# First node stage of a graph network merged into the message stage behind it

## What was changed

`nodes_attention` as a stage is gone. The attention stage now also stores, for every edge group, the gathered x rows and the normalized rows h of both ends, in the order of the edges, to two arrays in HBM (0.5 MB each a group). Message stage 1 gathers rows of `agg0` (130 columns) in place of x1 (131 columns), loads the kept x and h in order, and works out x1 and its layer norm for the 1024 edge ends of the group itself. Beside it, in the same loop, each step makes two of the 98 node groups with the operations of the old node stage, and stores x1 for the gated stage. Message stage 2 becomes a function of its own with unchanged operations.

```diff
-X1 = D + 3
+X1 = D + 2
...
+            def keep(g, s):
+                sp.wait_ge(h_ready, g + 1)
+                sp.sem_inc(sc.ticks, 1)
+                sp.dma_start(block_of(ends_x, g), x_ends[:, s, :, :].rearrange("p j d -> p (j d)")
+                             ).then_inc(x_kept[s], 16)
+                sp.dma_start(block_of(ends_h, g), h[:, s, :, :].rearrange("p j d -> p (j d)")
+                             ).then_inc(h_kept[s], 16)
+
...
+                if past(g, 1):
+                    keep(g - 1, 1 - s)
...
+                pool.wait_ge(x_kept[s], 16 * k)
...
+                    act.wait_ge(h_kept[s], 16 * k)
...
+def edges_message1(nc, c, ends_x, ends_h, agg_rows, idx_d, row_d, attr_d, table, groups, targets_all, isq_src, x_v, agg_v,
+                   x1_v, isq_all):
...
+            def node_loads(g, s):
+                for i in range(2):
+                    sp.dma_start(parts(nx, s, i), block_of(x_v, 2 * g + i)).then_inc(node_in[2 * s + i], 16)
+                    sp.dma_start(parts(nagg, s, i), block_of(agg_v, 2 * g + i)).then_inc(node_in[2 * s + i], 16)
...
+            def step(g, k, s):
+                e = s % 2
+                if past(g, 2):
+                    sp.wait_ge(src_in[e], 16 * T * half(k, s))
+                    sp.wait_ge(dst_in[e], 16 * T * half(k, s))
+                    sp.wait_ge(K.same_ready, g - 1)
+                    sp.wait_ge(K.saved, g - 1)
+                    sp.sem_inc(sc.ticks, 1)
+                    sp.wait_ge(x1e_ready, 2 * (g - 1))
+                    sp.sem_inc(sc.ticks, 1)
+                index_loads(sp, K, g, k, e, idx_d, row_d)
+                sp.dma_start(he[:, e, :, :].rearrange("p j d -> p (j d)"), block_of(ends_h, g)).then_inc(ends_in[e], 16)
+                sp.dma_start(xe[:, e, :, :].rearrange("p j d -> p (j d)"), block_of(ends_x, g)).then_inc(ends_in[e], 16)
+                if past(g, 4):
+                    node_stores(g - 4, s)
+                if ahead(g, groups):
+                    if past(g, 3):
+                        sp.wait_ge(nsum_ready, 2 * (g - 2))
+                        sp.sem_inc(sc.ticks, 1)
+                    node_loads(g + 1, (s + 1) % NS)
+            node_loads(0, 0)
...
+            def free(g, k, s):
+                pool.wait_ge(num_made, 2 * (g - 1))
+                pool.wait_ge(den_ready, g - 1)
+                pool.wait_ge(sdeg_ready, g - 1)
+            edge_pool(pool, K, groups, [(agg_rows, a_src, 0, src_in), (agg_rows, a_dst, T, dst_in)], free, table, out,
+                      out_ready, added, 4)
...
+            def divide(g, e, at):
+                dve.wait_ge(num_made, 2 * g + at + 1)
+                dve.wait_ge(rden_ready, g + 1)
+                for j in range(T):
+                    last = nc.vector.scalar_tensor_tensor(x1e[:, at * T + j, :], p_num[at][:, j, :],
+                                                          rden[:, at * T + j:at * T + j + 1], xe[:, e, at * T + j, :],
+                                                          ALU.mult, ALU.add)
+                last.then_inc(x1e_ready, 1)
...
+            def node_sums(g, k, s, i):
+                n = 2 * g + i
+                e = s % 2
+                dve.wait_ge(nnum_made, n + 1)
+                dve.wait_ge(nrden_ready, n + 1)
+                if past(g, NS):
+                    dve.wait_ge(x1_out[2 * s + i], 16 * k)
+                for j in range(T):
+                    last = nc.vector.scalar_tensor_tensor(nx1[:, s, i, j, 0:D], p_n[:, j, :], nrden[:, e, i, j:j + 1],
+                                                          nx[:, s, i, j, :], ALU.mult, ALU.add)
+                last.then_inc(nsum_ready, 1)
+                dve.wait_ge(nsdeg_ready, n + 1)
+                nc.vector.reciprocal(isq_all[:, bass.ds(T * n, T)], nsdeg[:, e, i, :]).then_inc(nisq_ready, 1)
+                dve.wait_ge(nsum_ready, n + 1)
+                if past(g, 1):
+                    dve.wait_ge(nx1_ready, n - 1)
+                pair_stats(nc, nstats1[:, i, :, :], nx1[:, s, i, :, 0:D]).then_inc(nstats1_ready, 1)
+
+            def node_affine1(g, s, i):
+                n = 2 * g + i
...
+            def step(g, k, s):
+                e = s % 2
+                if past(g, 2):
+                    for i in range(2):
+                        node_affine1(g - 2, (s - 2) % NS, i)
+                    messages(g - 2, e)
+                dve.wait_ge(src_in[e], 16 * T * (half(k, s) + 1))
+                dve.wait_ge(dst_in[e], 16 * T * (half(k, s) + 1))
+                if past(g, 1):
+                    dve.wait_ge(rden_ready, g)
+                nc.vector.tensor_scalar(den[:, :], a_ends[:, e, :, D], c["w_self"][:, :], None,
+                if past(g, 1):
+                    dve.wait_ge(x1e_ready, 2 * g)
+                nc.vector.reciprocal(rden[:, :], den[:, :]).then_inc(rden_ready, 1)
+                if past(g, 1):
+                    node_sums(g - 1, k if s else k - 1, (s - 1) % NS, 0)
+                dve.wait_ge(ends_in[e], 32 * (half(k, s) + 1))
+                if past(g, 1):
+                    dve.wait_ge(stats_ready, g)
+                    dve.wait_ge(u_ready, g)
+                divide(g, e, 0)
+                divide(g, e, 1)
+                dve.wait_ge(x1e_ready, 2 * (g + 1))
+                if past(g, 1):
+                    dve.wait_ge(off_ready, g)
+                pair_stats(nc, stats[:, :, :], x1e[:, :, :], 2 * T).then_inc(stats_ready, 1)
+                for i in range(2):
+                    node_moments(g, k, s, i)
+                affine(g)
+                nc.vector.reciprocal(isq_src[:, bass.ds(T * g, T)], sdeg[:, :]).then_inc(isq_ready, 1)
+                for i in range(2):
+                    node_affine(g, e, i)
+                if past(g, 1):
+                    node_sums(g - 1, k if s else k - 1, (s - 1) % NS, 1)
+                index_work(nc, dve, K, c, g, half(k, s), e, summed, targets_all, True)
+                if past(g, 2):
+                    stage_targets(nc, dve, K, g - 2, e, targets_all, added, True)
...
+            def step(g, k, s):
+                e = s % 2
+                if past(g, 1):
+                    hidden(g - 1, 1 - e)
+                    if ahead(g, groups):
+                        attributes(g + 1, 1 - e)
+                act.wait_ge(src_in[e], 16 * T * (half(k, s) + 1))
+                if past(g, 1):
+                    act.wait_ge(isq_ready, g)
+                nc.scalar.activation(sdeg[:, :], a_src[:, e, :, D + 1], ACT.Sqrt, bias=c["one"][:, :]
+                for i in range(2):
+                    node_degrees(g, k, s, i)
+                if past(g, 1):
+                    act.wait_ge(inv_ready, g)
+                root_of(std[:, :], stats[:, :, :], stats_ready, g + 1, std_ready)
+                for i in range(2):
+                    if past(g, 1):
+                        act.wait_ge(ninv_ready, 2 * g + i - 1)
+                    root_of(nstd[:, i, :], nstats[:, i, :, :], nstats_ready, 2 * g + i + 1, nstd_ready)
+                if past(g, 1):
+                    act.wait_ge(flipped, g)
+                for j in range(2 * T):
+                    last = nc.scalar.activation(u[:, j, :], x1e[:, j, :], ACT.Identity, scale=inv[:, j:j + 1],
+                                                bias=off[:, j:j + 1])
+                last.then_inc(u_ready, 1)
+                if past(g, 2):
+                    sums_out(g - 2, e)
+                node_rows(g, s, 0)
+                act.wait_ge(flipped, g + 1)
+                if past(g, 1):
+                    act.wait_ge(hid_made, g)
+                nc.scalar.activation(src_t[:, :], p_src[:, :], ACT.Relu).then_inc(src_t_ready, 1)
+                nc.scalar.activation(dst_t[:, :], p_dst[:, :], ACT.Relu).then_inc(dst_t_ready, 1)
+                node_rows(g, s, 1)
+                if past(g, 1):
+                    for i in range(2):
+                        node_roots1(g - 1, i)
+            attributes(0, 0)
+            attributes(1, 1)
...
+            def node_sum(g, s, i):
+                n = 2 * g + i
+                pe.wait_ge(nh_ready, n + 1)
+                if isinstance(n, int) and n == 0:
+                    pe.wait_ge(node_in[0], 32)
+                else:
+                    pe.wait_ge(nsum_ready, n)
+                nc.tensor.matmul(p_n[:, :, :], c["ident"][:, :], nagg[:, s, i, :, 0:D], start=True, stop=False)
+                nc.tensor.matmul(p_n[:, :, :], c["w_ident"][:, :], nh[:, i, :, :], start=False,
+                                 stop=True).then_inc(nnum_made, 1)
+
+            def end_sums(g, k, s):
+                e = s % 2
+                pe.wait_ge(src_in[e], 16 * T * (half(k, s) + 1))
+                pe.wait_ge(dst_in[e], 16 * T * (half(k, s) + 1))
+                pe.wait_ge(ends_in[e], 32 * (half(k, s) + 1))
+                if past(g, 1):
+                    pe.wait_ge(x1e_ready, 2 * g)
+                for at in range(2):
+                    rows = slice(at * T, (at + 1) * T)
```

(151 more changed lines are left out.)

286 lines of the change are left out of this document (173 added, 113 removed).

## What the kernel has to compute

```python
h = relu(layernorm(x))
x = x + attention(h, edge_index, beta)     # first node stage ends here: this x is x1
h = relu(layernorm(x))
x = x + gated(h, edge_index, edge_attr_4)  # message stage 1, then gated node stage
h = relu(layernorm(x))
x = x + message2(h, edge_index, edge_attr_64)
h = relu(layernorm(x))
x = x + convolution(h, edge_index)

def attention(x, beta, edge_index):
    row, col = (edge_index[0], edge_index[1])      # with one self loop per node
    norm = jnp.linalg.norm(x, axis=1)
    alpha = jnp.sum(x[row] * x[col], axis=1) / (norm[row] * norm[col])
    alpha = alpha * beta[0]                        # then a softmax over each row's edges
    out = jax.ops.segment_sum(alpha[:, None] * x[col], row, num_segments=num_nodes)

def gated(node_feats, edge_index, edge_feats, ...):
    msg_input = jnp.concatenate([h_src, h_dst, edge_feats], axis=-1)
    messages = jax.nn.relu(msg_input @ W_msg1 + b_msg1)
    messages = messages @ W_msg2 + b_msg2
    agg = jax.ops.segment_sum(messages, dst_idx, num_segments=n)
    ...
```

## Baseline

| what | value |
|---|---|
| time, median of three | 5178.82 us (5177.74 to 5179.68) |
| profiled execution, its own time | 5176.47 us |
| its span | 5174.8 us |
| busy over the span: PE, DVE, ACT, POOL | 60%, 47%, 50%, 56% |
| mean HBM traffic | 110 GB/s |
| `msg_row` load on the SyncE queue, issue to landing, median | 3.3 us |
| `natt_agg` load on the SyncE queue (260 KB), issue to landing, median | 3.1 us |

### One profiled run, no edit

One profiled execution on the slowest core, in us unless ns is written; L12 is line 12 of the kernel. 1 busy time (PEld: TensorE's weight loads), 2 busy tenths in 40 slices (PEclk: granted clock), 3 DMA queues, 4 the chain that ended last, 5 costly groups with the idle time before them and its releaser, 6 DMA issues. The chain is left out here.

```text
span 5174.8 us, 64182 instructions
## 1 busy us (share of the span) xinstructions
PE 3093.7 (60%) x13916; PEld 2112.7 (41%) x13916; DVE 2452.7 (47%) x8681; ACT 2583.1 (50%) x6425; POOL 2914.5 (56%) x2552
## 2 busy tenths in 40 slices
PE   1222222455455445499999688888789999832222
PEld 1111111211333333255555465555557777622222
DVE  3444444699222222178888233333268888711111
ACT  3555555566332233288888343333379999700000
POOL 4777777211777777612222677777711111277777
PEclk9555555799677776699999799989889999955555
DMA  7333334577333333355555333333334444333333
GB/s 279 87 86 87 87 88 104 152 235 222 68 62 59 60 59 61 44 188 204 204 204 189 73 68 66 66 66 67 52 121 143 141 144 140 120 63 59 60 60 48
DMA packets 382548, 567.13 MB, mean 110 GB/s; under 512 B 88418, under 2 KB 192039, under 8 KB 380828
## 3 DMA queue, kind: packets, MB, share of 16 engines
q0 software_dynamic: 180320, 219.93, 21.7%
q1 hardware_dynamic: 194950, 312.71, 18.8%
q10 hardware_dynamic: 7222, 33.88, 1.7%
HBM read 307.63 MB, written 258.63 MB: 109 GB/s over the span
## 5 line engine op out<-in xcount | busy, mean ns | idle before, releaser
L264 POOL DMA_INDIRECT agg<-msg_out,msg_target x392 | 629.0, 1605 | 162.2 <-issue 116.2
L240 PE MATMUL att_sums<-att_val,att_same 128*128 128x130 f32 x784 | 183.5, 427 | 752.6 <-ACT att_val L434 399.2
L240 PEld LDWEIGHTS att_sums<-att_val,att_same 128*128 128x128 f32 x784 | 171.1, 330 | 764.8 <-issue 764.8
L240 PE MATMUL conv_sums<-conv_x_dst,conv_same 128*128 128x128 f32 x784 | 181.2, 424 | 455.7 <-DMA conv_x_dst<-xw,conv_idx 216.8
L876 PE MATMUL msg_p_src<-ident,msg_u 128*128 128x128 f32 x392 | 146.1, 386 | 510.7 <-ACT msg_u L812 510.5
L969 POOL TENSOR_TENSOR gru_inv<-gru_var,power 128x4 f32<-128x4 f32 x98 | 146.7, 1497 | 506.5 <-DVE gru_var L1006 506.5
L1200 POOL DMA_DIRECT2D out_rows<-ff_res x98 | 53.0, 541 | 633.1 <-ACT ff_xw L1364 631.4
L264 POOL DMA_INDIRECT out_rows<-conv_out,conv_target x196 | 315.5, 1610 | 85.0 <-issue 66.8
L240 PEld LDWEIGHTS conv_sums<-conv_x_dst,conv_same 128*128 128x128 f32 x784 | 168.6, 327 | 468.2 <-issue 299.9
L264 POOL DMA_INDIRECT agg<-att_out,att_target x196 | 316.3, 1614 | 76.6 <-issue 57.3
L876 PEld LDWEIGHTS msg_p_src<-ident,msg_u 128*128 128x128 f32 x392 | 75.6, 193 | 530.7 <-ACT msg_u L812 530.4
(11 more groups left out here) (177 smaller groups left out, 10243.7 us busy)
## 6 DMA issues: line engine op xcount, KB each, us to landing
x<-natt_x POOLq DMA_DIRECT2D x98, 262.0 KB, 2.8
gru_x<-x SPq DMA_DIRECT2D x98, 262.0 KB, 2.7
natt_agg<-agg SPq DMA_DIRECT2D x98, 260.0 KB, 3.1
agg<-zero SPq DMA_DIRECT2D x49, 512.0 KB
natt_x<-in_x SPq DMA_DIRECT2D x98, 256.0 KB, 2.9
msg_row<-in_dst_row SPq DMA_DIRECT2D x98, 256.0 KB, 3.3
gru_agg<-agg SPq DMA_DIRECT2D x98, 256.0 KB, 3.2
xb<-gru_xb SPq DMA_DIRECT2D x98, 256.0 KB, 3.3
```

The costliest lines, as they stand in the source:

```text
L240: product = nc.tensor.matmul(sums[:, j, 0:columns], K.same[:, s, i, (j - first) * P:(j - first + 1) * P], rows[:, s, i, :], start=(i == fi ...
L264: pool.indirect_dma_start(table[:, :], bass.IndirectOffsetOnAxis(ap=K.target[:, s, j:j + 1], axis=0), out[:, s, j, :], None, compute_op=AL ...
```

## Forecast, written ahead of the run

VectorE bound the node stage, GpSimd message stage 1, with 20 us a step expected after the change. 5179 less 332 for the removed stage, plus 105 for message steps and 5 for attention stores, gave about 4955 us, range 4850 to 5080.

## Measured

Change in run time: -2.5%.

The changed kernel takes 5051.44 us (median, 5047.9 to 5057.65) beside 5178.83 us before: a ratio of 0.9753, 95% interval 0.9741 to 0.9764, 127.4 us less. The profiled execution has a span of 5046.3 us.

What follows compares the result with a forecast made beforehand.

Steps and rivals of the forecast that it cites:

- That step: Separate node stage: its removal takes away 332 us, 98 node groups at 3.39 us each.
- The index ring: Message stage 1: index load waits for targets saved two groups back; 38.6 us for two groups, 19.3 each.
- the longer chain: Message stage 1: work from gathered rows through end sums and transposes to hidden layer stands in sequence; no size given.
- VectorE's work for a step: Message stage 1: old and added VectorE work sums to 15.4 us, barely under GpSimd's 17.86 us.
- Traffic: Message stage 1: DMA work rises from 6.3 to 14.7 us a step, so gathers land later.
- The small terms: Message stage 1's earlier step taken as 17.86 us; attention's added stores cost about 5 us.
- The slower side: Message stage 1: DMA contention delays gathers and additions, chain turns serial; 26 us a step, about 5250 us; chance 0.09.

## Afterwards

### Why the prediction was right in direction and 96 us short

**The main cause of the gain.** The node stage of its own is gone: the 348.3 us between the last addition of attention and the first gather of the message stage became 9.8 us. The prediction said that 332 us would go, from 3.39 us a node group times 98; 338.5 us went, the barrier and the filling of the stage included. That step held.

**The main cause of what came back.** A step of message stage 1 grew from 17.46 to 21.25 us, 182 us over 48 steps. This is mostly waiting, not work that the engines can't hold: TensorE is busy for 75% of the stage, VectorE for 69% and GpSimd for 67%. Two closed rings of waits, one through the index load and one through the compute engines, hold the step above GpSimd's 17.9 us. With index loads two groups ahead, targets staged at the start of VectorE's step, and the end sums put before the node sums, all arithmetic and transfers kept, a step took 18.83 us and the kernel 4942.4 us (ratio 0.9542, against 0.9753 for the change as it is). By the ratios that is 109 us of the 182.

**The index ring was foreseen, and mis-sized.** The prediction said that the index load of a group waits for the targets (the rows that the additions go to) that VectorE now saves at the end of its step two groups back, and that two steps so take 38.6 us. The ring showed in the trace, at 43.3 us in one of the longer pairs of steps and 42.5 us in the mean: 15.6 us from rows to targets (16 were taken), 3.3 us for the load (3.3), 18.5 us of issuing, and 5.9 us until the last gather's rows were there. The last two were taken as 19.3 together and measured 24.4; a landing took 1.7 us before. The landing, 4.2 us longer each two steps, is the term that was sized too small. The prediction had said that gathers land later beside the traffic, but put only 0.7 us a step on it (20 in place of 19.3). With the index loads issued two groups ahead and all else kept, a step fell only from 21.25 to 20.46 us.

**The ring was not alone.** The prediction named the longer chain of gathered rows, end sums, division, statistics, u rows, transposes and hidden layer, and gave it no time. It added up VectorE's work for a step (15.4 us, measured 14.7) and never TensorE's, which went from 9.0 to 16.0 us. The chain is a ring of its own: the end sums of a group stand in TensorE's program behind the hidden layer and the node sum of the group before, and x1 of the ends, u (their normalized rows) and the sums have a single buffer. With the index loads ahead it showed alone: 12.7 us of TensorE from its transposes to the end sums of the next group, 7.8 us of VectorE and ScalarE until the next transposes, 20.5 us in all. Cutting the traffic from 182 to 86 GB/s on top left the step at 20.53 us, with VectorE waiting for TensorE and ScalarE only. Without the node arithmetic, but the index ring in place, it took 20.15 us. Each limit hides the other, so each remedy alone brought 0.7 to 1.1 us a step. With the index loads ahead, no node arithmetic and the traffic small, a step took 17.90 us, GpSimd's own pace.

**TensorE's clock is part of the second ring.** With the index loads ahead TensorE idled 4.3 us in each step, waiting for the u rows, and the granted clock was 0.50 in the 4 us that followed and 1.00 in the 10 us from the end of the hidden layer's first part; eight records of messages took 1.91 us there. With the end sums ahead of the node sums, and the targets staged first, eight such records took 1.06 us at a clock of 1.00 in a step where no such idle stretch came before them. The prediction had no term for it, and what the clock alone is worth wasn't tried.

**Traffic.** With the index ahead and no node arithmetic, a step took 19.50 us under the full transfers and 17.90 us with loads cut to 8 of 128 partitions: 1.6 us a step, 79 us in the whole. With the node arithmetic in place the same cut brought nothing, since the compute ring held the step. The DMA engines were busy for 13.4 us a step, where the prediction had 14.7 us. In the Trainium skill, "DMA: Bandwidth & Descriptors", section "Queues, rings and completion order", each DMA engine is said to go round between the queues that have work, a packet at a time. The trace agrees as far as it goes, without showing the turns themselves: a gather between SyncE's loads of 0.5 MB lands in 5.9 us, with those loads cut in 3.2 us, and in the kernel before in 1.7 us.

**The small terms.** The step before was taken as 17.86 us, from the middle of the stage; over the whole stage it was 17.46 us, since the first groups add nothing. From the first gather to the first step's `isq_src` operation it took 12.4 us more, which wasn't in the sum; a part of it is that the operation stands later in the step. Attention lost 15.7 us, not 5: 10.3 us of it stand before its first addition, when the tables are being cleared and the DMA share is 1.0 already (from 20 to 80 us, in both kernels). What in that start costs them wasn't tried. The whole miss adds up: 77 us on the steps as 182 - 105, 12.4 and 10.7 us, less 6.5 us on the stage that went, are 94 us, beside 96 us between 4955 and 5051.

**The slower side** was contention on the DMA engines that delays gathers and additions and turns the chain serial, at 26 us a step. It was there in small: 21.25 us. Against it stood that only one landing of gathers (5.9 us) enters the ring in two steps, and that GpSimd's issuing (18.5 of 43.3 us) was the largest part of it.

### What to carry to other kernels

When a stage is folded into the idle time of another, adding up busy time, of every engine, says only that it fits. What counts is where in the in-order program the operations now stand from which another engine or a load is released: here index loads and targets that had been made early in VectorE's step came to its end, and the ring back to GpSimd closed. An engine left waiting in such a ring can also lose its clock, which makes the ring longer. Two rings of nearly equal length hide one another, so that removing either seems to prove it harmless; only opening both shows what they cost. A reordering can be slower by itself (5055.7 us) and the best one with a second edit that gained nothing by itself (4942.4 us).

### What the runs showed of the hardware

Late landings don't show in GpSimd's own instructions. In the middle of the message stage, before and after:

```profile
L264 POOL DMA_INDIRECT agg<-msg_out,msg_target x122 | 196.4, 1610 | 37.2 <-issue 37.2
```

```profile
L284 POOL DMA_INDIRECT msg_a_ends<-agg,msg_idx x224 | 220.2, 983 | 68.3 <-issue 68.0 <-DMA msg_idx<-in_idx 0.3
L264 POOL DMA_INDIRECT agg<-msg_out,msg_target x112 | 179.9, 1606 | 132.5 <-issue 100.7 <-DMA agg<-msg_out,msg_target 31.8
```

An addition is 1610 and 1606 ns long, while the landing of gathers grew from 1.7 to 5.9 us. The Trainium skill, "Perfetto Trace Analysis", section "DMA Instruction — SWDGE (GPSIMD)", says that such a record ends when the descriptors are made, not when the data has moved; these rows agree.

A late landing costs TensorE twice. In the step whose rows came late it had been idle, and its first two end sums ran at half of the clock: two windows of 2 us of the changed kernel, at the first end sum of that step and of the next.

```profile
1523.30:1525.30 2.00, 1.98 (x3) 0.95 (x4) 1.97 (x9) 0.00 (x0) 1.70 (x2) 0.50 1.13 336
1544.40:1546.40 2.00, 2.00 (x6) 0.91 (x5) 1.84 (x8) 0.00 (x0) 1.70 (x2) 1.00 0.98 399
```

```profile
1523.32 2.07 PE L867 MATMUL msg_p_num_src<-msg_a_ends,ident 128*128 128x512 f32 x2 [3.01 <-issue]
...
1544.36 1.02 PE L867 MATMUL msg_p_num_src<-msg_a_ends,ident 128*128 128x512 f32 x2
```

The granted clock is 0.50 (1.2 GHz) in the first, behind 3.01 us of idle time, and 1.00 (2.4 GHz) in the second. In the run with all work kept and the fastest step the clock over the stage is 0.95, against 0.86 in the change as it is. It does not follow the sum of the waits: TensorE was busy for 75% of 600 us in the change as it is, for 79% with the index loads ahead alone, and for 78% in the fastest of the two orders, at clocks of 0.86, 0.84 and 0.95. With the index loads ahead alone it idled in 29 stretches of up to 4.6 us; in the run at 0.95 about the same idle time lay in 70 stretches, 64 of them of 1.8 us in the mean.
